# A decoder layer with a selective scan: gate of y and last pair's maximum change places on VectorE

### What is the reference?

```python
# mixer (the selective scan)
raw, gate = split(x @ W_in)                  # 256 channels each
h  = silu(causal_conv(raw, conv_w) + conv_b)
ts, Bmat, C = split(h @ W_x)                 # 64, 16, 16
dt = softplus(ts @ W_dt + b_dt)
state = exp(dt * A) * state + dt * Bmat * h  # along the sequence, 256 channels x 16 states
y = (sum over states of state * C) + h * D
x = layernorm(x + (y * silu(gate)) @ W_out)
# cross-attention, 16 heads of 8
p = softmax(mask(qh @ kh.T / sqrt(8)))
x = layernorm(x + (p @ vh) @ Wo.T + bo)
# feed-forward
x = layernorm(x + tanh(x @ weight @ aux_weight1 @ aux_weight2 + bias))
```

### What does the change do?

In a group's first step, VectorE's order was: divide (pair 2), maximum (pair 3), gate of y's second half, subtraction (pair 3). It becomes: divide, gate, maximum, subtraction. The waits belong to the operations and move with them: the gate waits for TensorE's last pair of y, the maximum for the scores of pair 3, the subtraction for the maximum. The order of the last, shorter iterations (`end_t`) stays.

```diff
                 def first_u(n):
                     if n == 0:
                         divide(2, step, k)
-                        pair_max(3, k)
                     if n == 3:
                         divide(3, step, k)
...
                 def second_u(n):
                     if n == 0:
+                        pair_max(3, k)
                         subtract_max(3, k)
                     if n == 5:
                         second_norm()
```

### What does the profiler show before the change?

How to read it: one execution, slowest core, us unless ns; L and a number is a source line. 1 busy time by engine, 2 the same in 40 slices (tenths; PEclk the granted TensorE clock), 3 DMA queues, 4 the chain that set the end, 5 groups by cost and what they waited for, 6 DMA issues and landing times.

```text
span 1130.8 us, 19095 instructions
## 1 busy us (share of the span) xinstructions
PE 918.3 (81%) x6404; PEld 435.5 (39%) x6404; DVE 1015.4 (90%) x1450; ACT 769.6 (68%) x1291; POOL 983.7 (87%) x568
## 2 busy tenths in 40 slices
PE   5656897988989797897979889797988988876883
PEld 2212343443434343443434344343434434332452
DVE  3689999999999999899999999989999999999951
ACT  3465767668686767768677786857668696756652
POOL 3699988989999999989899999989999999999712
PEclk9769898999999899898989999888999999899996
DMA  4855654754647485552747556454755546484000
GB/s 113 214 142 133 141 146 108 176 107 110 147 97 178 91 207 105 152 132 79 171 89 200 111 141 137 108 149 87 206 104 136 135 108 147 88 207 91 13 18 19
DMA packets 128082, 142.58 MB, mean 126 GB/s; under 512 B 35601, under 2 KB 69874, under 8 KB 127986
## 3 DMA queue, kind: packets, MB, share of 16 engines
q1 hardware_dynamic: 127986, 141.37, 53.3%
HBM read 115.08 MB, written 22.02 MB: 121 GB/s over the span
## 4 chain that ended last, share of the span: by engine, by line
DVE 26%; PE 21%; POOL 17%; ACT 16%; issue 12%; DMA 5%; SPq 2%; DVEq 0%; ACTq 0%; POOLq 0%
DVE st L1112 16%; POOL dbu L1317 8%; POOL st L1325 6%; PE ps L592 4%; PE ps L528 3%; DMA u_rep<-u_rows 3%; ACT ps L768 3%; DVE nmax L1081 3%; DVE st L1119 3%; PE ps L610 2%; ACT x L786 2%; PE ps L541 2%; POOL rstd L1284 2%; PE ps L571 2%; ACT prT L757 2%
## 5 line engine op out<-in xcount | busy, mean ns | idle before, releaser
L1317 POOL TENSOR_TENSOR dbu<-u_rep,b_rep 128x1024 f32<-128x1024 f32 x256 | 599.5, 2361 | 30.8 <-DMA u_rep<-u_rows 30.8
L1112 DVE TENSOR_TENSOR_SCAN st<-ps,dbu 128x512 f32<-128x512 f32 x512 | 595.7, 1205 | 32.9 <-ACT ps L768 18.1
L768 ACT ACTIVATE ps<-dt_rep,a_rep 128x504 f32<-128x504 f32 x512 | 341.4, 682 | 130.1 <-DVE st L1112 125.5
L1325 POOL TENSOR_TENSOR st<-st,c_rep 128x1024 f32<-128x1024 f32 x112 | 264.3, 2360 | 36.5 <-DVE st L1112 36.5
L571 PE MATMUL ps<-st,ysel 128*32 128x512 f32 x1024 | 156.1, 686 | 61.7 <-DVE st L1119 38.5
L1119 DVE TENSOR_TENSOR st<-st,ps 128x1024 f32<-128x1024 f32 x144 | 175.0, 1215 | 2.3
L592 PE MATMUL ps<-xTp,w_conv 128*128 128x512 f32 x256 | 129.3, 632 | 3.1 <-ACT xTp L757 3.1
L541 PE MATMUL ps<-ident,pr 128*128 128x128 f32 x512 | 69.5, 279 | 30.6 <-ACT pr L799 24.6
L528 PE MATMUL ps<-nmax,ident 128*128 128x512 f32 x120 | 68.6, 701 | 28.8 <-DVE nmax L1081 28.8
L554 PEld LDWEIGHTS ps<-v_bd,prT 128*64 128x64 f32 x2048 | 65.5, 138 | 51.2 <-issue 27.4
L541 PEld LDWEIGHTS ps<-ident,pr 128*128 128x128 f32 x512 | 57.9, 143 | 68.8 <-issue 43.3
(11 more groups left out here) (125 smaller groups left out, 1232.0 us busy)
## 6 DMA issues: line engine op xcount, KB each, us to landing
dt_rep<-dt_rows SPq DMA_DIRECT2D x124, 256.0 KB, 4.8
u_rep<-u_rows SPq DMA_DIRECT2D x124, 256.0 KB, 7.3
b_rep<-bc_rows SPq DMA_DIRECT2D x256, 64.0 KB, 4.7
c_rep<-bc_rows SPq DMA_DIRECT2D x256, 64.0 KB, 3.3
dt_rows<-dt SPq DMA_DIRECT2D x32, 256.0 KB, 2.4
u_rows<-u SPq DMA_DIRECT2D x32, 256.0 KB, 2.7
x_in<-in_x_dram SPq DMA_DIRECT2D x16, 256.0 KB, 3.0
ctx_in<-in_ctx_dram SPq DMA_DIRECT2D x16, 256.0 KB, 5.8
```

The source lines that it names most:

```text
L768: A(batches(da[:, c, :])[:, :, 1:], batches(dt_rep[:, first + c, :])[:, :, 1:], ACT.Exp, scale=a_rep[:, first + c, q:q + 1]).then_inc(exp_ ...
L1112: V.tensor_tensor_scan(st[:, states(k, n), c * R:(c + 1) * R], da[:, c, :], dbu[:, (k * STEPS + n) % NDB, c * R:(c + 1) * R], 0.0, ALU.mul ...
L1317: Q.tensor_tensor(dbu[:, (group * STEPS + n) % NDB, :].rearrange("p (c r) -> p c r", c=2), u_rep[:, first:first + 2, :], b_rep[:, q, :].un ...
L1325: Q.tensor_tensor(both, both, c_rep[:, pair % NQ, :].unsqueeze(1).to_broadcast([P, 2, R]), ALU.mult).then_inc(cs_pool, 1)
```

### What were the times without the change?

| | |
|---|---|
| time, median of 3 (lowest to highest) | 1127.47 us (1125.44 to 1129.58) |
| the profiled execution: its time, its span | 1132.93 us, 1130.8 us |
| VectorE (DVE) busy | 1015.4 us, 90% |
| GpSimd (POOL) busy | 983.7 us, 87% |
| TensorE (PE) busy | 918.3 us, 81% |
| ScalarE (ACT) busy | 769.6 us, 68% |
| mean granted TensorE clock | 0.914 |
| scans on VectorE (L1112) | 512 of 1205 ns, 595.7 us |
| maxima on VectorE (L1081) | 64 of 1203 ns, 77.0 us |
| subtractions on VectorE (L1088) | 34 of 1216 ns, 41.3 us |
| gates of y on VectorE (L1126) | 32 of 672 ns, 21.5 us |

### Faster or slower?

The edit cost 1.6% of the run time.

The changed kernel took 1146.03 us (median of 4 runs, 1141.82 to 1149.18), the kernel before 1127.75 us: 1.58% slower, the ratio being 1.0158 with a 95% interval of 1.0131 to 1.0184. The forecast was slower, but by 6 us, and the time is 7 us above the top of its range.

The account below looks back on a forecast made before the run. VectorE, with almost no gap, was taken to bound the kernel: 14 x 0.55 = 7.7 us of delay, a fifth of it vanishing in waits, gave +6 us. Forecast 1133.5 us, between 1126 and 1139.

Parts of the forecast that it names:

- VectorE has almost no gap there, so its delay shows: Around the moved gate and maximum, VectorE has almost no gap in a group of about 66 us; nothing is removed.
- The gate would wait 0.44 us for y: In a group's first step, VectorE is free for the gate at 555.34, but y is there only at about 555.78.
- The rival forecast: Modelled matmul ends are late, y is there at 555.3, output product's 3.5 us waits go: about 1124 us; chance of faster 0.1.
- the output product would gain little from an earlier gate: Gated half ready about 0.6 us earlier, but the output product's weight loads wait for it only 3.5 us in all.
- A maximum right before its subtraction costs 0.1 us: On VectorE, the dependent pair loses the 0.09 us overlap a maximum has with an independent gate; estimated 0.1 us.
- 14 x 0.55 = 7.7 us: Subtraction and following scan begin 0.5 to 0.6 us later in the 14 groups with both operations: 7.7 us.
- A fifth of it vanishes in other waits: Part of the delay vanishes in waits such as VectorE's scans for ScalarE's exponentials (18.1 us, 23 places); a fifth taken.

### Why was the prediction wrong: the direction held, the size did not?

**The cause, by the runs.** The change made VectorE wait for TensorE's last add of y, and put the maximum right in front of the subtraction that needs it. Together that made the first step of a group 0.78 us longer in most of 14 groups, 10.7 us in all, in the trace. The kernel lost 18.3 us (1127.75 to 1146.03). With y complete early, as most of TensorE's last add was left out, the same new order cost only 1.75 us over the old one with the same add left out. Part of the rest goes along with TensorE's clock at the ends of groups: 7 of 12 groups ended partly at 1.2 GHz after the change, 5 of 12 before, and such a group lasts 2.0 us longer than one that ends at 2.4 GHz (67.3 against 65.3 us, after the change).

The steps of the forecast, one by one, each in a few words first.

**VectorE has almost no gap there, so its delay shows.** Right. A fill of 0.8 us put in front of the subtraction, with the old order and no wait for y, lengthened the first step by 0.92 us and the kernel by 22 us, more than the change did.

**The gate would wait 0.44 us for y.** Right in kind, too small. The gate started 0.58 us later than the maximum had. I took the end of the matmuls in the timeline as the time at which VectorE may start, but the gate started 0.14 us behind it (494.94 and 495.08 us). The rival forecast, that these ends are late and the gate waits for nothing, failed the same way. That the output product would gain little from an earlier gate was right: its weight loads still waited 1.3 us for the gate, where they had waited 3.5 us.

**A maximum right before its subtraction costs 0.1 us.** It cost 0.17 us: 1.30 us from start to start, against 1.13 us to an instruction that doesn't need it. The Trainium skill, page "VectorE: DVE Perf Modes", section "The DRAIN you can't avoid", reports a chain of eight copies that took as long with a semaphore after each as with one after the last. This pair is another case, a maximum and a subtraction that waits for its result, and here the step cost 0.17 us; the measurement decides.

**14 x 0.55 = 7.7 us.** The term was mis-sized: 0.78 us where I had 0.55, 10.7 us in all. That is 3 of the 12 us by which the forecast was short.

**A fifth of it vanishes in other waits.** This is the step that failed, in size and in sign: nothing came back on balance, and 5.5 us were added. I looked for waits that a late VectorE would shorten, and not for what else moves when all later work of a group shifts. In the profiled executions, 5.5 of the 16.25 us between the spans stand outside that delay of the first steps: 2.8 us in groups 2 to 13, 0.4 us in group 14, 3.5 us from the last group's start on, less 1.2 us gained in groups 0 and 1. (The fifth that didn't vanish is 1.5 us of the miss, and the medians lie 2 us further apart than the spans.) Of the 2.8 us the trace shows the way: TensorE is idle for 1.86 us near a group's end, until VectorE's maximum of pair 2 is there. In some groups its clock falls there, and the next products take 5.2 us in place of 3.6. From the last group's start on the mean granted clock was 0.84, against 0.87 before; how the 3.5 us come about there was not followed up. The profile of the kernel before had both signs before the prediction: a mean clock of 0.914, and groups of 67.8 us beside groups of 64.3 us in the timeline. I quoted one length, about 66 us, and took it for all.

**How the runs hold this up.** With the gap filled, by the next convolution's first products ahead of the ones that wait for the maximum, no group from 2 to 13 ended at the low clock, and the changed order was 1.9 us slower than the old one (1124.02 against 1122.08 us), where it had been 18.3 us. That is less than the delay of the first step, still 0.56 us a group, would give. In the profiled executions 11 of 12 groups of the old order then had a long low stretch in their middle, where 4 of 12 had it in the new order; but the old order's was its slowest run, 4 us above its median, so this explains the traces and not the 1.9 us. In groups where the stretches stood alike, the difference was 0.60 us, the delay itself. The Trainium skill, page "TensorE: Matmul & The Clock Gate", section "HAM oscillation — how this bites in real kernels", tells of a kernel in which TensorE's waits for DMA between bursts of work let its clock fall each time, and advises to restructure the loop so that TensorE stays warm. The traces agree in part: with a wait of 1.86 us for VectorE in every group, 5 and 7 of 12 groups had a low end, the others none; without it no group had one.

**What spoke against a simple sum.** With the maximum cut in two around the gate, VectorE did not wait at the gate and lost only 0.27 us in the first step (3.8 us in all), yet the kernel lost 11.8 us, and 8 of 12 groups ended at the low clock. With the last add of y cut short, so that y was early, the changed order lost 0.18 us in the first step and cost 1.75 us. So a small delay cost 8 us more than itself in one kernel, and nothing more in another; in their profiled executions 8 and 2 of 12 groups had a low end.

**What stays open.** That the low stretches follow from the shift of the work was read from traces and supported by filling one gap in both orders, which also lets the next convolution start earlier and so gives the group's end slack; the two effects were not told apart. How many groups have one for a given delay was not predicted by anything here, and the split of 10.7 and 5.5 us is of one execution of each kernel. Runs of the changed kernel spread from 1141.8 to 1149.2 us, with mean clocks of 0.901 to 0.912.

### What carries over to other kernels?

Where an engine is 90% busy and another produces its input just in time, an independent instruction of one microsecond in front of the dependent one was worth its place here: moving it behind cost 0.78 us a turn. Before pricing a shift by the delay alone, look at the turns of the loop one by one: if equal turns have two lengths with different granted clocks, the time of a change can be its delay plus or minus what the turns that go from one kind to the other gain or lose, as here. The cure was elsewhere than the change: filling TensorE's wait at the group's end gave 0.3% in the old order and took away nearly all of the new order's loss.

### What did the hardware show that I had not expected?

- A wait of TensorE of 1.86 us, the same in every group from 2 to 13, went with a fall of its clock in or right behind it in some groups and not in others: 5 of 12 before, 7 of 12 after. The low stretches shown here have a granted clock of 0.50 or 0.51.
- Groups with a low stretch at their end lasted 2.0 us longer on average after the change, 1.2 to 1.9 us where the rest of the group had its low stretches at the same places. Two of 3.4 us, about 18 and 32 us behind the start, stand in 8 of 12 groups in either kernel, the shortest of 64.3 us too; TensorE is busy in them.
- VectorE started the gate 0.14 us behind the end that the profile models for the matmuls it waited for, in each of the 14 first steps after the change.
